# Late norms by GpSimd's power, another order around the first experts, and the output in halves

## The chip, the cores and the metric

The kernel runs on the 8 cores of one Trainium2 chip. Each core owns 512 of the 4096 rows and computes all else that it needs itself. The time is the device time of the slowest core, in microseconds (us). In the profile the engines are PE (TensorE), DVE (VectorE), ACT (ScalarE), POOL (GpSimd) and SP (SyncE, which issues the transfers).

## The reference, cut to what matters

```python
x = x + L0_gnn(layernorm(x), x2, adj)   # two branches of adj @ ., three layers each, merged
x = x + L0_ffn(layernorm(x)[None])[0]   # router, top half of the rows by weight, gelu MLP
x = x + L1_gnn(layernorm(x), adj)       # where(adj < 1, exp(-(1/adj - 1)**2 * 2), 0) @ (z @ W + B)
x = x + L1_ffn(layernorm(x)[None])[0]   # 8 experts, the best 2 of each row

def L1_ffn(x, Wg, bg, W1, b1, W2, b2):
    top, idx = top_k(x @ Wg.T + bg, 2)
    combine = sum(softmax(top)[..., None] * one_hot(idx, 8))
    for e in range(8):
        h = relu(x @ W1[e].T + b1[e])
        out = out + combine[..., e:e + 1] * (h @ W2[e].T + b2[e])
```

A layernorm is (x - mean) / sqrt(var + 1e-5) over 128 features.

## The kernel before

A row tile is 128 rows, a chunk is 4 tiles (512 rows), there are 8 chunks of all the rows, and chunk 0 is the core's own. Each engine has its own program, written out by hand, and runs it in order; semaphores tie them together. Large products are made in float32r from high and low parts: three matmuls (`split3`, the lines 1225 to 1227) stand for one. ScalarE makes the high part, VectorE or GpSimd the low one by a subtraction.

Up to about 480 us run the two products with `adj` and the first feed-forward net. After that:

- Late chunks. For each of the 8 chunks GpSimd adds state and net output (`with_ffn`, L483) into one of two buffers in turn, VectorE takes statistics (`stats_after`, L898), and `late_norm` (called for the chunks 4 to 6 together and for chunk 7) makes mean and variance (`moments`, 6 steps), the reciprocal root (`rsqrt`: 3 steps to start, 3 x 3 of Newton, L785 to L794), `shift` (L1044 to L1048) and `second_norm` (L1096 to L1099). `select` (L1103) then changes XU, ScalarE writes the normalised tile (L699), and TensorE multiplies it with the weights (`neighbours`, L1402), the core's own first half (h = 0, columns 0 to 255) ahead of its second. `residual_in` (L1410) stands ahead of the last tile of the first half. GpSimd's `place_ones` (a memset, then for each of two buffers a memset and two affine selects, L514 to L520) makes the ones by which a row of shares is spread over 128 partitions.
- The norm of each half. TensorE leaves x of the half in bank 6 (`weighted`, L1416). VectorE takes statistics, `rsqrt`, and z (L1134); TensorE transposes z (`normed_turn`, L1423); ScalarE makes zhi (L713), VectorE zlo (L1137), ScalarE zT (L715).
- The experts 0 and 1 in halves. For the first half `half_up` puts x @ W1 into the banks 1 to 4, ScalarE takes relu and high part of each of four blocks (`first_half`, L721, L723), GpSimd the low part (L529), and `half_down` multiplies by W2. `experts_in(1)`, the zhi of the second half, stands behind both `first_half` in ScalarE's program.
- From there on, for each expert: VectorE evicts three blocks (`hidden_full`, L1148) and ScalarE the fourth (`hidden_last`, L748); ScalarE makes the high parts (`hidden_high`, L739; L750); GpSimd makes three low parts (L539) and VectorE the fourth (`last_low`, L1156). `expert_share` (L1496) spreads the row of shares, ScalarE copies it (`share`, L757), and VectorE's `combine` takes bias, share and sum (L1194, L1198). The shares come from `choose` and `combine_weights` on VectorE, are transposed on TensorE (L1529) and copied on ScalarE (L768).
- The end. Sum and last term are added to bank 6 by transposing matmuls (L1548), VectorE copies bank 6 (L1219), and SyncE issues one transfer of 256 KB (L395).

Of the kernel before, what the change touches and what calls it, by code (L numbers as in the profile page):

```python
# [23 lines left out]
def build_program(nc, adj_tiles, x_in, x2_in, wpack_in, rows_in, moe_w1_in, moe_w2_in, sens_dram, parts_dram, out, cols, first_cols, rows):  # L24
# [54 lines left out]
    with ctx:  # L79
# [192 lines left out]

        msk_ready, ln_done, rec_done, q_ready, sens_ready = sem("msk_ready"), sem("ln_done"), sem("rec_done"), sem("q_ready"), sem("sens_ready")
        ones_col = sem("ones_col")

        cnt_ready, cnt_done = sem("cnt_ready"), sem("cnt_done")
        nmr_ready, xu_ready, z2_ready = sem("nmr_ready"), sem("xu_ready"), sem("z2_ready")
# [17 lines left out]
        def _(sp):  # L295
# [95 lines left out]
                load_weights(u)  # L391
            for q in range(E // EG):
                load_parts(w2hi, w2lo, 1, q, w2_in)
            sp.wait_ge(out_ready, 1)
            sp.dma_start(out_v, outt[:, :, :]).then_inc(stored, 16)  # L395
            sp.wait_ge(stored, 16)

        @block.gpsimd
        def _(pool):
# [104 lines left out]
            for f in range(NC):  # L504
                if f + 2 < NC:
                    zp_low(f + 2)
                if f >= 2:
                    with_ffn(f - 2)
            with_ffn(NC - 2)
            with_ffn(NC - 1)  # L510

            def place_ones():

# [8 lines left out]

            place_ones()

            for e in range(2):

                for k in range(HB):
                    pool.wait_ge(hhi_a, e * HB + k + 1)
                    pool.tensor_tensor(hlo[e][:, k, HALF[0]], hfull[e][:, k, HALF[0]], hhi[e][:, k, HALF[0]].bitcast(f32),  # L529
                                       ALU.subtract).then_inc(hlo_a, 1)  # L530

            for e in range(E):
                if e >= 2:
# [9 lines left out]
        def _(act):  # L543
# [185 lines left out]
            first_half(1)  # L729
            experts_in(1)  # L730

            def hidden_high(e):
                if e >= 2:

                    act.wait_ge(down2_done, e - 1)
                h = own_half(e)
                for k in range(KP):
# [25 lines left out]
            act.activation(pe2[:, :], pd[:, :], ACT.Exp).then_inc(exp_ready, 1)  # L763
            hidden_high(1)
            hidden_last(1)
            act.wait_ge(cT_done, 1)
            act.wait_ge(cT_cleared, 1)
            act.activation(cTs[0:2 * E, :], bank[7][0:2 * E, :], ACT.Copy).then_inc(cT_ready, 1)  # L768
            for e in range(E):
                if e >= 2:  # L770
                    share(e)
                if e + 2 < E:
                    hidden_high(e + 2)
                if e < 2:
                    share(e)
                if e + 2 < E:
                    hidden_last(e + 2)

        @block.vector
        def _(dve):  # L780
# [325 lines left out]
            def late_norm(f, end):  # L1106

                a, b = f * CT, end * CT
                for chunk in range(f, end):
                    stats_after(chunk)  # L1110
                dve.wait_ge(xa_used, b)
                moments(b - a, bnx, T + a)
                rsqrt(mv[:, T + a:T + b, 1], b - a, T + a)
                shift(T + a, b - a, a, b)
                second_norm(a, b)

# [8 lines left out]
                select(i)  # L1125


            for h in range(2):
                dve.wait_ge(t1_done, h + 1)
                stats(lambda k: bank[6][:, (h * HT + k) * D:(h * HT + k + 1) * D], HT)  # L1130
                rsqrt(mv[:, 0:HT, 1], HT)
                for k in range(HT):
                    t = h * HT + k
                    dve.tensor_scalar(z[:, t, :], bank[6][:, t * D:(t + 1) * D], mv[:, k, 0:1], rs_y[:, k:k + 1],  # L1134
                                      ALU.subtract, ALU.mult).then_inc(z3_ready, 1)
                dve.wait_ge(zhi_ready, h + 1)
                dve.tensor_tensor(zlo[:, HALF[h]], bank[(5, 7)[h]][:, HALF[h]], zhi[:, HALF[h]].bitcast(f32),  # L1137
                                  ALU.subtract).then_inc(zlo_ready, 1)

            def hidden_full(e):  # L1140
                if e >= 2:

                    dve.wait_ge(hlo_ready, KP * (e - 1))
                for k in range(KP):
# [28 lines left out]
            def combine_weights():  # L1173

                dve.wait_ge(exp_ready, 1)
                own.link(dve.tensor_scalar(ps1[:, :], pe2[:, :], 1.0, None, ALU.add))
                own.link(dve.reciprocal(prob[:, 0, :], ps1[:, :]))
                own.link(dve.tensor_tensor(prob[:, 1, :], pe2[:, :], prob[:, 0, :], ALU.mult))
                own.do(dve.tensor_tensor(hot[:, :, :], iota8[:, :, :], topf[:, :, 0:1].to_broadcast([P, CT, E]), ALU.is_equal))
                own.link(dve.tensor_tensor(comb[:, :, :], iota8[:, :, :], topf[:, :, 1:2].to_broadcast([P, CT, E]), ALU.is_equal))  # L1180
                own.do(dve.tensor_tensor(hot[:, :, :], hot[:, :, :], prob[:, 0, :].unsqueeze(2).to_broadcast([P, CT, E]), ALU.mult))
                own.link(dve.tensor_tensor(comb[:, :, :], comb[:, :, :], prob[:, 1, :].unsqueeze(2).to_broadcast([P, CT, E]), ALU.mult))
                own.link(dve.tensor_tensor(comb[:, :, :], comb[:, :, :], hot[:, :, :], ALU.add))
                own.link(dve.tensor_copy(combr[:, :, :], comb[:, :, :]))
                dve.tensor_copy(comb2[:, :, 0:E], combr[:, :, :].bitcast(f32)).then_inc(comb_ready, 1)
                dve.tensor_tensor(comb2[:, :, E:2 * E], comb[:, :, :], combr[:, :, :].bitcast(f32), ALU.subtract).then_inc(comb_ready, 1)

            def combine(e):
# [2 lines left out]
                dve.wait_ge(cb_ready, e + 1)  # L1191
                if e >= 2:
                    dve.wait_ge(acc_done, e - 1)
                dve.scalar_tensor_tensor(out=acc[:, :] if e == 0 else scaled[:, :], in0=bank[(5, 0)[e % 2]][:, :], scalar=wp[:, a:a + 1],  # L1194
                                         in1=cbs[e % 2], op0=ALU.add, op1=ALU.mult).then_inc(y_used, 1)
                if 0 < e < E - 1:
                    dve.wait_ge(y_used, e + 1)
                    dve.tensor_tensor(acc[:, :], acc[:, :], scaled[:, :], ALU.add).then_inc(acc_done, 1)  # L1198
# [3 lines left out]
            last_low(0)  # L1202
            hidden_full(1)
            combine_weights()
            last_low(1)
            hidden_full(2)
            combine(0)
            hidden_full(3)
            last_low(2)
            combine(1)  # L1210
            for e in range(2, E):
                if e + 2 < E:
                    hidden_full(e + 2)
                if e + 1 < E:
                    last_low(e + 1)
                combine(e)
            dve.wait_ge(final_done, 1)
            dve.wait_ge(pick_ready, 2)
            dve.tensor_copy(outt[:, :, :], bank[6][:, :].rearrange("p (t d) -> p t d", t=CT)).then_inc(out_ready, 1)  # L1219

        @block.tensor
        def _(pe):
# [216 lines left out]
            normed_turn(0)  # L1439
            neighbours(NC - 1, (1,)).then_inc(sum_done, 1)  # L1440

            def expert_up(e):
                pe.wait_ge(w1_in[e // EG], 32)
                for k in range(HB):

                    if k < KP:
                        pe.wait_ge(hfull_ready, KP * (e - 1) + k + 1)
# [21 lines left out]
            def half_down(e, h, blocks=range(HB)):  # L1469
# [2 lines left out]

                    pe.wait_ge(zT2_ready, 1)
                for k in blocks:
                    if h == 0:
                        pe.wait_ge(hlo_a, HB * e + k + 1)
# [47 lines left out]
            half_up(1, 1)  # L1524
            half_down(0, 1)
            expert_up(2)
            pe.wait_ge(comb_ready, 2)
            for t in range(CT):
                last = pe.transpose(bank[7][0:2 * E, t * P:(t + 1) * P], comb2[:, t, :], ident[:, :])  # L1529
            last.then_inc(cT_done, 1)  # L1530
            half_down(1, 1)
            expert_share(0)
            for e in range(1, E - 1):
                if e >= 2:
                    expert_share(e)
                if e + 2 < E:
                    expert_up(e + 2)
                if e < 2:
# [6 lines left out]
            for part, ready, steps in ((acc, acc_done, E - 2), (scaled, y_used, E)):  # L1545
                pe.wait_ge(ready, steps)
                for t in range(CT):
                    last = pe.matmul(bank[6][:, t * D:(t + 1) * D], part[:, t * P:(t + 1) * P], ident[:, :], start=False,  # L1548
                                     stop=part is scaled and t == CT - 1, skip_group_check=True)
            last.then_inc(final_done, 1)  # L1550


# [69 lines left out]
```

## Time and profile before

| | |
|---|---|
| median of 3 runs (lowest, highest) | 576.3 us (575.44, 577.03) |
| the profiled execution | 577.37 us, span of its slowest core 575.7 us, of the others 571.7 to 573.1 |
| TensorE's granted clock, by core | 0.990 to 0.997 of full speed |
| busy share of the span | PE 95%, DVE 73%, ACT 61%, POOL 31% |
| chain that ended last | PE 74%, DVE 12%, POOL 6%, ACT 3%, DMA 2%, issue 2% |

All times in a timeline are from the start of the span, on core 0, the slowest. A row gives the start, the length, the engine, the line of the kernel, the operation with output<-inputs, the shapes and the count; in brackets stands how long the engine was idle before, and what ended that. Matmuls overlap one another, so a TensorE row's length is more than the distance to the next.

### The profile page before, as it was taken

To read this page: it belongs to the slowest core of one execution; us is meant where nothing else is said; L and a number is where in the kernel's file an instruction comes from. 1 tells how busy PE (TensorE), PEld (TensorE's weight loads), DVE (VectorE), ACT (ScalarE), POOL (GpSimd) and SP (SyncE) were. 2 spreads that over 40 slices of the span, in tenths; PEclk is the share of its full clock that TensorE was granted. 3 is DMA by queue.
4 is the path that set the end of the run, shared out by engine and by line. 5 is a ranking of instruction groups with operands and counts; after the bars stand their busy time and mean duration, and the time that the engine had idled before them with its cause. 6 is when DMAs were issued, how large, how long until landed. Compare 5 with 4: busy or idle time off the path is not lost.

```text
span 575.7 us, 7130 instructions; the slowest of 8 cores (571.7 to 575.7 us)
## 1 busy us (share of the span) xinstructions
PE 546.9 (95%) x2461; PEld 438.0 (76%) x2461; DVE 419.8 (73%) x793; ACT 349.2 (61%) x513; POOL 178.1 (31%) x171
## 2 busy tenths in 40 slices
PE   2688989999999999999999999999999999999997
PEld 2476868888888888888888888888865666887785
DVE  3374966687768869777886966667659788938896
ACT  4567657568657657865765763455336766637663
POOL 4677940022031002203120220341203331306784
PEclk9979989999999999999999999999999999999999
DMA  8966867759986887997899697897049701930000
GB/s 213 353 187 219 245 230 223 237 184 308 286 275 248 269 288 194 302 293 234 272 294 277 214 307 227 214 272 242 4 149 313 268 1 36 281 124 1 2 1 18
DMA packets 36868, 119.53 MB, mean 208 GB/s; under 512 B 3936, under 2 KB 4704, under 8 KB 36704
## 3 DMA queue, kind: packets, MB, share of 16 engines
q1 hardware_dynamic: 36832, 119.08, 66.7%
q8 instruction: 19, 0.31, 0.2%
q14 instruction: 17, 0.14, 0.1%
HBM read 102.03 MB, written 17.04 MB: 207 GB/s over the span
## 4 chain that ended last, share of the span: by engine, by line
PE 74%; DVE 12%; POOL 6%; ACT 3%; DMA 2%; issue 2%; SPq 1%; DVEq 0%; ACTq 0%; POOLq 0%
PE bank L1225 22%; PE bank L1227 21%; PE bank L1226 21%; PE bank L1270 3%; PE bank L1303 2%; DMA raw<-adj_tiles_dram 2%; PE bank L1402 2%; DVE XU L1103 1%; ACT hT L557 1%; POOL gparts L458 1%; ACT ahi L567 1%; DVE rs_y L794 1%; POOL gparts L462 1%; PE bank L1260 1%; DVE hfull L1148 1%
## 5 line engine op out<-in xcount | busy, mean ns | idle before, releaser
L827 DVE TENSOR_TENSOR alo<-raw,ahi 128x1024 fp32r<-128x1024 f32 x128 | 167.6, 1316 | 106.6 <-ACT ahi L567 105.7
L1225 PE MATMUL bank<-ahi,xhi 128*128 128x512 f32 x512 | 204.9, 400 | 18.6 <-DVE alo L827 17.8
L567 ACT ACTIVATE ahi<-raw 128x1024 fp32r<-128x1024 f32 x128 | 134.9, 1058 | 129.4 <-PE bank L1227 117.2
L1226 PE MATMUL bank<-alo,xhi 128*128 128x512 f32 x512 | 201.8, 394 | 0.0
L1227 PE MATMUL bank<-ahi,xlo 128*128 128x512 f32 x512 | 201.2, 393 | 0.0
L1225 PEld LDWEIGHTS bank<-ahi,xhi 128*128 128x128 f32 x512 | 97.5, 190 | 41.8 <-DVE alo L827 19.5
L1226 PEld LDWEIGHTS bank<-alo,xhi 128*128 128x128 f32 x512 | 97.7, 191 | 20.8 <-issue 0.7
L1227 PEld LDWEIGHTS bank<-ahi,xlo 128*128 128x128 f32 x512 | 97.5, 190 | 21.0
L491 POOL TENSOR_TENSOR phi<-stage,cp 128x512 fp32r<-128x512 f32 x16 | 20.7, 1291 | 116.3 <-DMA stage<-moe_w_dram 116.3
L467 POOL TENSOR_SCALAR rs_v<-mv 128x4 f32<-128x4 f32 x7 | 2.5, 358 | 155.1 <-DVE mv L866 155.1
L539 POOL TENSOR_TENSOR hlo<-hfull,hhi 128x512 fp32r<-128x512 f32 (+1 forms) x24 | 31.6, 1345 | 12.3 <-ACT hhi L739 12.2
L1402 PE MATMUL bank<-wt,VM 128*128 128x256 f32 x128 | 28.6, 380 | 1.3 <-ACT VM L699 1.3
L1303 PE MATMUL bank<-hT,wp 128*128 128x512 f32 x64 | 29.5, 599 | 0.0
L493 POOL TENSOR_TENSOR plo<-stage,phi 128x512 fp32r<-128x512 f32 x16 | 27.9, 1743 | 1.3
L636 ACT ACTIVATE ms<-bank,wp 128x512 f32<-128x512 f32 x42 | 27.6, 674 | 1.1 <-PE bank L1227 1.1
L1402 PEld LDWEIGHTS bank<-wt,VM 128*128 128x128 f32 x128 | 23.9, 190 | 5.3 <-issue 2.3
L844 DVE SCALAR_TENSOR_TENSOR sens<-sens 128x1024 f32<-128x1024 f32 x16 | 25.1, 1570 | 0.0
L850 DVE SCALAR_TENSOR_TENSOR sens<-sens 128x1024 f32<-128x1024 f32 x16 | 25.1, 1567 | 0.0
L474 POOL TENSOR_TENSOR zp<-zT,zp 128x512 fp32r<-128x512 f32 x8 | 11.0, 1379 | 43.2 <-ACT zp L594 43.2
L914 DVE TENSOR_TENSOR mparts<-ms,mparts 128x512 fp32r<-128x512 f32 x28 | 22.1, 829 | 0.0
L603 ACT ACTIVATE hT<-bank,wp 128x512 f32<-128x512 f32 x32 | 19.9, 711 | 3.5 <-PE bank L1227 3.4
L557 ACT ACTIVATE hT<-XU,nmr,rs_y 128x128 f32<-128x128 f32 x32 | 13.1, 482 | 10.6 <-POOL nmr L426 10.6
(231 smaller groups left out, 805.2 us busy)
## 6 DMA issues: line engine op xcount, KB each, us to landing
raw<-adj_tiles_dram SPq DMA_DIRECT2D x128, 512.0 KB, 5.9
sens<-adj_tiles_dram SPq DMA_DIRECT2D x16, 512.0 KB, 7.4
sens_dram<-sens SPq DMA_DIRECT2D x16, 512.0 KB, 7.0
wt<-sens_dram SPq DMA_DIRECT2D x8, 1024.0 KB, 12.0
stage<-moe_w_dram SPq DMA_DIRECT2D x16, 256.0 KB, 6.3
parts_dram<-phi SPq DMA_DIRECT2D x16, 256.0 KB, 6.2
parts_dram<-plo SPq DMA_DIRECT2D x16, 256.0 KB, 6.8
w1hi<-parts_dram SPq DMA_DIRECT2D x4, 512.0 KB, 21.5
```

The source lines that it names most:

```text
L493: pool.tensor_tensor(lo, src, hi.bitcast(f32), ALU.subtract).then_inc(wlo_ready, 1)
L539: pool.tensor_tensor(hlo[e % 2][:, k, h], hfull[e % 2][:, k, h], hhi[e % 2][:, k, h].bitcast(f32), ALU.subtract).then_inc(hlo_ready, 1)
L567: act.activation(ahi[n % R1][:, :], raw[n % A1][:, :], ACT.Copy).then_inc(hi_ready, 1)
L636: act.activation(ms[:, b, :], bank[2 + b][:, :], ACT.Relu, bias=wp[:, a:a + 1]).then_inc(m_ready, 1)
L827: dve.tensor_tensor(alo[n % R1][:, :], raw[n % A1][:, :], ahi[n % R1][:, :].bitcast(f32), ALU.subtract).then_inc(lo_ready, 1)
L844: dve.scalar_tensor_tensor(out=sens[s][:, :], in0=sens[s][:, :], scalar=1.0, in1=sens[s][:, :], op0=ALU.is_lt, op1=ALU.mult).then_inc(msk_ ...
L850: dve.scalar_tensor_tensor(out=sens[s][:, :], in0=sens[s][:, :], scalar=2.0, in1=sens[s][:, :], op0=ALU.subtract, op1=ALU.mult).then_inc(q ...
L1225: pe.matmul(dst, whi, mhi, start=start, stop=False)
L1226: pe.matmul(dst, whi, mlo, start=False, stop=False)
L1227: return pe.matmul(dst, wlo, mhi, start=False, stop=stop)
L1303: pe.matmul(down_bank(f)[:, :], wp1[:, a:a + D], hidden(f)[:, k, :], start=k == 0, stop=k == HB - 1).then_inc(down_done, 1)
L1402: last = pe.matmul(bank[(2, 0)[h]][:, HALF[h]], VM[:, i * CT + t, :], wt[i][:, t, HALF[h]], start=i == 0 and t == 0, stop=i == NC - 1 and ...
```

## The change

In words:

- `late_norm` takes mean and variance by one `bn_aggr` for each tile. The reciprocal root is made by GpSimd in `late_scale`: an addition and a power of -0.5. Its call for the chunks 4 to 6 stands ahead of `with_ffn(7)` in GpSimd's program, that for chunk 7 behind it and ahead of `place_ones`.
- The norm of the second half has its root from GpSimd in the same way. GpSimd takes only block 0 of the first low parts of expert 0; VectorE takes the blocks 1 to 3, between its statistics and z.
- TensorE: `normed_turn(1)` and `half_up(0, 1)` come earlier, `half_down(1, 1)` ahead of the transposed shares, `expert_share(0)` between the third and fourth block of `expert_up(3)`. ScalarE has the first high part of expert 2 ahead of the copy of the transposed shares. VectorE has `last_low(1)` within `combine_weights`, and `last_low(2)` behind the first block of `hidden_full(3)`.
- The last `combine` runs in halves of 256 columns. ScalarE copies the second half of the residual to z at expert 2. The accumulating matmuls put the first half into bank 6 and the second into bank 2; ScalarE copies the first, VectorE adds bank 2 and z for the second, and each half has its own transfer.

```diff
+            sp.wait_ge(out_a_ready, 1)
+            sp.dma_start(out_v[:, 0:HT, :], outt[:, 0:HT, :]).then_inc(stored, 16)
             sp.wait_ge(out_ready, 1)
-            sp.dma_start(out_v, outt[:, :, :]).then_inc(stored, 16)
-            sp.wait_ge(stored, 16)
+            sp.dma_start(out_v[:, HT:CT, :], outt[:, HT:CT, :]).then_inc(stored, 16)
+            sp.wait_ge(stored, 32)
...
+            def late_scale(f, end):
+                s = slice(T + f * CT, T + end * CT)
+                pool.wait_ge(late_stat, end * CT - LATE)
+                own.link(pool.tensor_scalar(rs_v[:, s], mv[:, s, 1], EPS, None, ALU.add))
+                pool.tensor_tensor(rs_y[:, s], rs_v[:, s], mhalf[:, 0:1].to_broadcast([P, (end - f) * CT]), ALU.pow).then_inc(late_rs, end - f)
+
             with_ffn(NC - 2)
+            late_scale(LATE // CT, NC - 1)
             with_ffn(NC - 1)
+            late_scale(NC - 1, NC)
...
+            first_low(0, 0)
+            pool.wait_ge(half_stat, HT)
+            own.link(pool.tensor_scalar(rs_v[:, 0:HT], mv[:, 0:HT, 1], EPS, None, ALU.add))
+            pool.tensor_tensor(rs_y[:, 0:HT], rs_v[:, 0:HT], mhalf[:, 0:1].to_broadcast([P, HT]), ALU.pow).then_inc(half_rs, 1)
+            for k in range(HB):
+                first_low(1, k)
...
             hidden_high(1)
             hidden_last(1)
+            hidden_high(2, range(0, 1))
             act.wait_ge(cT_done, 1)
...
                 if e + 2 < E:
-                    hidden_high(e + 2)
+                    hidden_high(e + 2, range(e == 0, KP))
                 if e < 2:
                     share(e)
                 if e + 2 < E:
                     hidden_last(e + 2)
+                if e == 2:
+                    act.activation(z[:, HT:CT, :], bank[6][:, HALF[1]].rearrange("p (t d) -> p t d", t=HT), ACT.Copy).then_inc(res_ready, 1)
+            act.wait_ge(final_a, 1)
+            act.wait_ge(pick_ready, 2)
+            act.activation(outt[:, 0:HT, :], bank[6][:, HALF[0]].rearrange("p (t d) -> p t d", t=HT), ACT.Copy).then_inc(out_a_ready, 1)
...
-                moments(b - a, bnx, T + a)
-                rsqrt(mv[:, T + a:T + b, 1], b - a, T + a)
+                for t in range(T + a, T + b):
+                    dve.bn_aggr(mv[:, t, :], bnx[:, t, :]).then_inc(late_stat, 1)
+                dve.wait_ge(late_stat, b - LATE)
+                dve.wait_ge(late_rs, end - LATE // CT)
                 shift(T + a, b - a, a, b)
...
-                stats(lambda k: bank[6][:, (h * HT + k) * D:(h * HT + k + 1) * D], HT)
-                rsqrt(mv[:, 0:HT, 1], HT)
+                if h == 0:
+                    stats(lambda k: bank[6][:, k * D:(k + 1) * D], HT)
+                    rsqrt(mv[:, 0:HT, 1], HT)
+                else:
+
+                    for k in range(HT):
+                        own.do(dve.bn_stats(bn6[:, k, :], bank[6][:, (HT + k) * D:(HT + k + 1) * D]))
+                    own.wait()
+                    for k in range(HT):
+                        dve.bn_aggr(mv[:, k, :], bn6[:, k, :]).then_inc(half_stat, 1)
+                    dve.wait_ge(half_stat, HT)
+                    for k in range(1, HB):
+                        first_low(k)
+                    dve.wait_ge(half_rs, 1)
...
-                dve.scalar_tensor_tensor(out=acc[:, :] if e == 0 else scaled[:, :], in0=bank[(5, 0)[e % 2]][:, :], scalar=wp[:, a:a + 1],
-                                         in1=cbs[e % 2], op0=ALU.add, op1=ALU.mult).then_inc(y_used, 1)
+                for m, used in ((slice(0, CW), y_used),) if e < E - 1 else ((HALF[0], y_half), (HALF[1], y_used)):
+                    dve.scalar_tensor_tensor(out=acc[:, m] if e == 0 else scaled[:, m], in0=bank[(5, 0)[e % 2]][:, m], scalar=wp[:, a:a + 1],
+                                             in1=cbs[e % 2][:, m], op0=ALU.add, op1=ALU.mult).then_inc(used, 1)
...
             combine_weights()
-            last_low(1)
             hidden_full(2)
             combine(0)
-            hidden_full(3)
+            hidden_full(3, range(0, 1))
             last_low(2)
+            hidden_full(3, range(1, KP))
             combine(1)
...
+            dve.wait_ge(res_ready, 1)
             dve.wait_ge(final_done, 1)
             dve.wait_ge(pick_ready, 2)
-            dve.tensor_copy(outt[:, :, :], bank[6][:, :].rearrange("p (t d) -> p t d", t=CT)).then_inc(out_ready, 1)
+            dve.tensor_tensor(outt[:, HT:CT, :], bank[2][:, HALF[1]].rearrange("p (t d) -> p t d", t=HT), z[:, HT:CT, :], ALU.add).then_inc(out_ready, 1)
...
             half_down(0, 0)
+            normed_turn(1)
             half_down(1, 0, range(0, 2))
-            normed_turn(1)
+            half_up(0, 1)
             half_down(1, 0, range(2, HB))
-            half_up(0, 1)
             pe.wait_ge(zT2_ready, 2)
...
             expert_up(2)
+            half_down(1, 1)
             pe.wait_ge(comb_ready, 2)
             for t in range(CT):
                 last = pe.transpose(bank[7][0:2 * E, t * P:(t + 1) * P], comb2[:, t, :], ident[:, :])
             last.then_inc(cT_done, 1)
-            half_down(1, 1)
+            expert_up(3, range(0, 3))
             expert_share(0)
+            expert_up(3, range(3, HB))
...
+            pe.wait_ge(acc_done, E - 2)
+            pe.wait_ge(res_ready, 1)
+            final_add(acc, range(CT))
+            pe.wait_ge(y_half, 1)
+            final_add(scaled, range(HT)).then_inc(final_a, 1)
+            pe.wait_ge(y_used, E)
+            final_add(scaled, range(HT, CT)).then_inc(final_done, 1)
```

## Rows read from the trace of the kernel before

**Rows 1.** Waits, 478 to 576 us: engine line <- releaser: us, times, longest.
```profile
PE bank L1402 <- ACT VM L699: 1.3, 1, 1.3
...
PE bank L1529 <- DVE comb L1186: 0.8, 1, 0.8
...
PE bank L1423 <- DVE z L1134: 0.7, 1, 0.7
...
PE bank L1225 <- DVE hlo L1156: 0.4, 1, 0.4
```

**Rows 2.** TensorE's timeline, 502 to 506 us: start, length, instruction, [idle before <-releaser].
```profile
502.85 1.05 PE L1410 MATMUL bank<-XU,ident 128*128 128x128 f32 x8
...
505.17 3.69 PE L1402 MATMUL bank<-wt,VM 128*128 128x256 f32 x16 [1.26 <-ACT VM L699]
```

**Rows 3.** Timelines of VectorE, ScalarE and TensorE, 519 to 528 us.
```profile
519.63 0.57 DVE L792 SCALAR_TENSOR_TENSOR rs_t<-rs_y 128x2 f32<-128x2 f32 x1
...
523.02 0.42 ACT L723 ACTIVATE hhi<-hfull 128x256 fp32r<-128x256 f32 x1
...
524.66 0.39 ACT L713 ACTIVATE zhi<-bank 128x256 fp32r<-128x256 f32 x1 [1.23 <-PE bank L1423]
...
525.60 0.35 PE L1225 MATMUL bank<-zhi,w1hi 128*128 128x256 f32 x1 [0.26 <-issue]
...
527.10 0.95 PE L1522 MATMUL bank<-wp,zT 128*128 128x8 f32 x8
```

**Rows 4.** Timelines of TensorE, VectorE and ScalarE, 534 to 551 us.
```profile
534.98 0.60 PE L1529 MATMUL bank<-ident,comb 128*16 128x128 f32 x4 [0.84 <-DVE comb L1186]
...
535.17 2.06 DVE L1148 TENSOR_SCALAR hfull<-bank,wp 128x512 f32<-128x512 f32 x3
...
538.28 0.68 ACT L748 ACTIVATE hfull<-bank,wp 128x512 f32<-128x512 f32 x1
...
539.14 0.39 PE L1225 MATMUL bank<-zhi,w1hi 128*128 128x512 f32 x1
...
543.32 1.00 DVE L1198 TENSOR_TENSOR acc<-acc,scaled 128x512 f32<-128x512 f32 x1
...
543.48 0.39 PE L1496 MATMUL bank<-cTs,pick 128*128 128x512 f32 x1
...
550.35 2.07 DVE L1148 TENSOR_SCALAR hfull<-bank,wp 128x512 f32<-128x512 f32 x3 [0.52 <-PE bank L1227]
```

**Rows 5.** Timelines of VectorE and SyncE at the end.
```profile
572.23 0.69 DVE L1219 COPY outt<-bank 128x512 f32<-128x512 f32 x1 [1.26 <-PE bank L1548]
...
572.95 0.39 SPq L395 DMA_DIRECT2D out_dram<-outt  x1
```

**Rows 6.** VectorE's timeline, 491 to 504 us.
```profile
491.87 0.17 DVE L1044 SCALAR_TENSOR_TENSOR rs_v<-mv,rs_y 128x12 f32<-128x12 f32 x1
...
496.11 0.86 DVE L898 BATCH_NORM_STATS2 bnx<-x 128x6 f32<-128x128 f32 x4
...
497.08 0.16 DVE L805 TENSOR_TENSOR rs_t<-bnx 128x4 f32<-128x4 f32 x1
...
502.18 0.16 DVE L1044 SCALAR_TENSOR_TENSOR rs_v<-mv,rs_y 128x4 f32<-128x4 f32 x1
...
503.20 1.14 DVE L1103 SCALAR_TENSOR_TENSOR XU<-VM,sel,XU 128x128 f32<-128x128 f32 x4
```

**Rows 7.** GpSimd's groups by shape: busy us, mean ns of one, idle before.
```profile
L468 POOL TENSOR_TENSOR rs_y<-rs_v,mhalf 128x4 f32<-128x4 f32 x7 | 7.3, 1038 | 0.6
...
L424 POOL TENSOR_TENSOR rs_y<-rs_v,mhalf 128x8 f32<-128x8 f32 x3 | 5.8, 1935 | 0.2
```

**Rows 8.** GpSimd's timeline, 490 to 502 us.
```profile
490.51 1.31 POOL L483 TENSOR_TENSOR x<-XU,VM 128x512 f32<-128x512 f32 x1 [3.87 <-ACT VM L618]
...
497.03 0.53 POOL L517 MEMSET outt<- 128x512 f32 x1 [4.75 <-DVE bnx L898]
...
500.52 0.64 POOL L520 TENSOR_SCALAR_AFFINE_SELECT x<-x 128x512 f32<-128x512 f32 x1
```

More of the change, by code:

```diff
@@ L274, in build_program @@
         ones_col = sem("ones_col")
+        late_stat, late_rs = sem("late_stat"), sem("late_rs")
+        half_stat, half_rs = sem("half_stat"), sem("half_rs")
+        hlo_b, out_a_ready, final_a = sem("hlo_b"), sem("out_a_ready"), sem("final_a")
+        y_half, res_ready = sem("y_half"), sem("res_ready")
         cnt_ready, cnt_done = sem("cnt_ready"), sem("cnt_done")
@@ L523, in _, with first_low @@
             place_ones()
[L525 to L530, printed above, removed]
+            def first_low(e, k):
+                pool.wait_ge(hhi_a, e * HB + k + 1)
+                pool.tensor_tensor(hlo[e][:, k, HALF[0]], hfull[e][:, k, HALF[0]], hhi[e][:, k, HALF[0]].bitcast(f32),
+                                   ALU.subtract).then_inc(hlo_a, 1)
+            first_low(0, 0)
[4 more added lines that the diff above has]
+                first_low(1, k)
             for e in range(E):
@@ L730, in _, with hidden_high @@
             experts_in(1)
-            def hidden_high(e):
+            def hidden_high(e, blocks=range(KP)):
                 if e >= 2:
@@ L736, in hidden_high @@
                 h = own_half(e)
-                for k in range(KP):
+                for k in blocks:
                     act.wait_ge(hfull_ready, e * KP + k + 1)
@@ L1125, in _, with first_low @@
                 select(i)
+            def first_low(k):
+                dve.wait_ge(hhi_a, k + 1)
+                dve.tensor_tensor(hlo[0][:, k, HALF[0]], hfull[0][:, k, HALF[0]], hhi[0][:, k, HALF[0]].bitcast(f32),
+                                  ALU.subtract).then_inc(hlo_b, 1)
             for h in range(2):
                 dve.wait_ge(t1_done, h + 1)
-                stats(lambda k: bank[6][:, (h * HT + k) * D:(h * HT + k + 1) * D], HT)
-                rsqrt(mv[:, 0:HT, 1], HT)
+                if h == 0:
[11 more added lines that the diff above has]
+                    dve.wait_ge(half_rs, 1)
                 for k in range(HT):
@@ L1138, in _, with hidden_full @@
                                   ALU.subtract).then_inc(zlo_ready, 1)
-            def hidden_full(e):
+            def hidden_full(e, blocks=range(KP)):
                 if e >= 2:
                     dve.wait_ge(hlo_ready, KP * (e - 1))
-                for k in range(KP):
+                for k in blocks:
                     a = cols["moe_b1"][0] + HB * e + k
@@ L1183, in combine_weights @@
                 own.link(dve.tensor_tensor(comb[:, :, :], comb[:, :, :], hot[:, :, :], ALU.add))
+                last_low(1)
                 own.link(dve.tensor_copy(combr[:, :, :], comb[:, :, :]))
@@ L1440, in _, with expert_up @@
             neighbours(NC - 1, (1,)).then_inc(sum_done, 1)
-            def expert_up(e):
+            def expert_up(e, blocks=range(HB)):
                 pe.wait_ge(w1_in[e // EG], 32)
-                for k in range(HB):
+                for k in blocks:
                     if k < KP:
@@ L1474, in half_down @@
                 for k in blocks:
-                    if h == 0:
-                        pe.wait_ge(hlo_a, HB * e + k + 1)
+                    if h == 0 and e == 0 and k:
+                        pe.wait_ge(hlo_b, k)
+                    elif h == 0:
+                        pe.wait_ge(hlo_a, 1 if e == 0 else k + 2)
                     elif k < KP:
@@ L1535, in _ @@
                     expert_share(e)
-                if e + 2 < E:
-                    expert_up(e + 2)
-                if e < 2:
+                    if e + 2 < E:
+                        expert_up(e + 2)
+                else:
                     expert_share(e)
@@ L1542, in _, with final_add @@
                 expert_down(e + 1)
[L1545 to L1550, printed above, removed]
+            def final_add(part, tiles):
+                for t in tiles:
+                    last = pe.matmul(bank[6 if t < HT else 2][:, t * D:(t + 1) * D], part[:, t * P:(t + 1) * P], ident[:, :],
+                                     start=part is acc and t == HT, stop=part is scaled and t in (HT - 1, CT - 1), skip_group_check=True)
+                return last
+            pe.wait_ge(acc_done, E - 2)
[5 more added lines that the diff above has]
+            final_add(scaled, range(HT, CT)).then_inc(final_done, 1)
 def kernel(**inputs):
```

## The prediction

> **What bounds the kernel now.** I read the page first: TensorE is busy for 95% of the span at a granted clock of 0.99, so only what shortens TensorE's own stream or fills its idle time can move the end. Next comes the view of waits for the last 98 us, where all the edits lie; there TensorE stood still for four named reasons, 1.26, 0.84, 0.65 and 0.41 us long [rows 1]. Then the timelines of each engine around those places, to see which step is late next. The reader is to see in them: (a) TensorE finishes the residual matmuls at 503.90 and starts the last neighbour tile only at 505.17, behind VectorE's last norm [rows 2]; (b) the norm of the second half delays zhi, and the first expert matmul of that half starts at 525.60 [rows 3]; (c) the transposes of the expert weights start at 534.98 behind VectorE, after which everything runs expert by expert [rows 4]; (d) a copy of 0.69 us and a transfer issued at 572.95 close the span of 575.7 [rows 5].
>
> **Late norms by GpSimd.** For chunk 7 the twelve dependent VectorE steps of rsqrt and the six of moments go; four bn_aggr, one add and one pow come. Before: statistics at 496.11, the shift at 502.18, the selects from 503.20 to 504.34, and TensorE 0.83 us later [rows 2, 6]. Now the pow costs 1.04 us for 4 columns and 1.94 for 8 [rows 7], so by that slope 2.8 for the 12 columns of chunks 4 to 6 (an estimate) and 0.6 for the two of the half. I reckon 0.3 us for the add in front and 0.1 for each crossing between engines. The call for chunks 4 to 6 thus gives VectorE its result near 491.7, where it had its own at 491.87 [rows 6]: nothing won. Yet the addition for chunk 7, issued on GpSimd at 490.51 before and 1.31 long [rows 8], now stands behind that pow in GpSimd's queue, and the shift needs operands from the same memory port. It waits for it, to 493.0: the first late norm becomes 1.1 us later, and chunk 7's statistics start at 497.2. TensorE has chunks 4 to 6 of the first half between, and finishes them only at 502.85 [rows 2], so that is hidden; without that cover it would cost its 1.1 us. From 497.2: 0.87 statistics, 0.45 bn_aggr, 0.4 add and crossing, 1.04 pow, 0.1 crossing: 500.1. Then 1.02 of shift and second norm and 1.14 of selects (the distances of rows 6): 502.3. TensorE could start at 503.1, so its residual matmuls, ending at 503.90, decide: **the 1.26 goes wholly**, with 0.8 to spare.
>
> place_ones moves behind this pow, so GpSimd's two memsets and four affine selects (each 0.64, [rows 8]) run beside VectorE's selects. How they meet isn't shown. What is: a small VectorE step beside GpSimd's subtraction took 0.57 instead of 0.16 [rows 3, 6], while one with two tensor operands beside a memset took 0.16 [rows 6, 8]. The bounds: no lock (0), or two affine selects let in between the four selects (2 x 0.64 = 1.3, TensorE at 504.4, gain 0.8). I take 0, since the first affine select comes 1.2 us after the pow, when most steps are past. The ones end near 505, and the copies of them on ScalarE near 505.6, ahead of the first sum at 505.8. The Trainium skill (SBUF — State Buffer, two separate sides) says that the pair of ports is locked for a whole instruction, and against a two-input VectorE step only by a GpSimd step that reads SBUF. By it the memsets would cost nothing, as the row beside the memset bears out; a lock by every GpSimd step would add 1.05 and TensorE would still start by 504.2.
>
> **Second-half norm.** Nine Newton steps and three of the start leave VectorE; three low parts (256 wide, about 0.42 each) come, between bn_aggr and z. They wait for ScalarE's high parts, the fourth of which ends about 520.2, so z is ready by 521.6 instead of 524.2. GpSimd has its add and 0.6 of pow between two low parts, and the hlo parts of expert 1 wait for ScalarE anyway. But ScalarE's queue has first_half(1) ahead of zhi, and that ends at 523.44 [rows 3]. **So zhi comes at 523.45 instead of 524.66: 1.2 us, not 2.6.** half_up(0, 1) now stands ahead of half_down(1, 0, 2:4) and starts at 524.4; but six matmuls at 0.125 (twelve take the 1.50 from 525.60 to 527.10, [rows 3]) that used to fill the wait now come after it, 0.7. TensorE reaches the gate 0.5 earlier.
>
> **Expert order.** half_down(1, 1) (12 x 0.125 = 1.5) is moved ahead of the transposes; last_low(1) goes into the combine weights, 0.35 on their chain, so that these matmuls have their last operand. The 0.84 wait disappears, and the transposes are done at about 535.2, by which half_down(1, 1) is already behind: before the shares TensorE is 1.5 us ahead. Then comes what takes it back. expert_up(3, 0:3) needs VectorE's three evictions, 2.06 long and starting at 535.17 [rows 4]; they start at 534.6 now (0.5 for the gate, 0.4 for last_low no longer between, less 0.35), so the third is there at 536.65. The third block then takes 0.7, share(0) follows at 537.4, ScalarE copies it at 537.85 (in its queue ahead of hidden_last(2)), and hidden_last's relu starts 0.48 later and takes 0.68 [rows 4]: 539.0. expert_up(3)'s last block, at 539.14 before, starts at 539.06. **The 1.5 us have become 0.1 and an idle place of 1.4 us.** After it last_low(2) comes before two of three evictions, which removes the wait of 0.41; those two then come 0.65 later, and cb_ready for share(2) waits behind them on ScalarE, near 543.0 instead of the 543.48 at which share(2) ran. Here 0.4 is won. VectorE's sum, 1.00 beside GpSimd [rows 4], then starts beside the next GpSimd part and may be held 0.5, which reaches TensorE at the last block of expert_down(3) and would undo it. Bounds for this whole part 0 to -0.8 (0.1 and 0.41 and a little), I take -0.2. From expert 4 on TensorE sets the pace with 0.52 of slack on VectorE [rows 4]. The residual's copy (256 wide, 0.4) lies in ScalarE's idle time at expert 2; without that it would cost 0.4.
>
> **The end.** The last combine in halves frees nothing for TensorE: its eight accumulations take until 571.1, the time at which scaled is ready. final_add ends at 572.2 as before. Then VectorE adds 256 columns from PSUM, 0.42 instead of the copy of 0.69 [rows 5]: -0.27. The first half is copied by ScalarE and issued at about 572.2, and SP is busy 0.39 with it [rows 5], free for the second at 572.7. That one is half the size; from issue to the end of the span took 2.75 for the whole. Bounds for the transfer: 0 (all latency) to half of it less a latency nobody shows, which I cap at -0.5; I take -0.2. By the same page of the Trainium skill (the DMA setup-cost knee) a transfer has a fixed part of about 2 us and 436 GB/s on top; 128 KB less is then an estimated 0.3.
>
> **Sum.** -1.26 - 0.2 - 0.27 - 0.2 = -1.9. The profiled execution took 577.4 (span 575.7 and 1.7 around it) and becomes 575.5; it lies 1.1 above the median of the runs, 576.3, which becomes **574.4**. This kernel's measurement tells 0.3% (1.7 us) from no change.
>
> **Rivals.** *The expert waits go for good*: if ScalarE's copy of share(0) doesn't hold hidden_last and the bank evictions keep up, then 0.65, 0.84 and 0.41 [rows 1] all go: -1.26 - 1.9 - 0.5 = -3.7, 572.6. For it speaks that TensorE is 1.5 ahead at the transposes; against it the chain to 539.06 above. Chance 0.20. *The expert part gives nothing and the short transfer nothing*, for the lock takes part of the first wait too: -0.8 - 0 - 0.27 = -1.1, 575.2. Chance 0.27. *Slower, by the lock in the expert cadence*: VectorE's order is now out of step with GpSimd's low parts, and the sum or last_low is held by a further GpSimd part of 1.3 in each of the five sums from expert 2 to 6. Each step has 0.52 of slack [rows 4]; from there on every us counts on TensorE. Held 1.3 in five steps: 5 x 0.8 = 4.0, less 1.7: +2.3, 578.6. Against it: before, both already met in every step, and the slack was left over. Chance 0.08. The forecast has 0.45, with a range of its own of 573.6 to 575.0.
>
> **Range and chances.** 572.4 to 576.4: the first rival, the bounds of the lock, the transfer and the expert part, and half of the last. Faster by over 0.3% means under 574.6: the first rival and seven tenths of the forecast, 0.52. Within: the rest of it and the second rival, 0.40. Slower: 0.08.
>
> **What would show it.** Right: no wait of TensorE ahead of the last neighbour tile; zhi directly behind ScalarE's last first_half copy; no wait at the transposes but one of about 1.4 us on ScalarE's relu ahead of expert_up(3)'s last block; share(2) less than 0.5 earlier against the transposes' gain; the last VectorE step 0.4 long. Wrong: a TensorE start of the last tile after 504.0 on this clock, or an idle VectorE shorter than before in the steps of experts 3 to 6.

## The result, and the profile after

The changed kernel takes 573.93 us (median of 12 runs, 571.94 to 575.57) against 576.23 for the kernel before beside it: a ratio of 0.9956, 95% interval 0.9942 to 0.9971. The medians are 2.3 us apart; the ratio leaves out two slow runs of the kernel before (606.5 and 614.5 us) and makes it 2.5 us less (0.44%). 1.9 less and 574.4 us were forecast. The profiled execution took 575.16 us, the span of its slowest core (core 1) 573.4.

The first 500 us, which the change doesn't touch, differ by some us between cores and executions. So I read the gain from the **closing stretch**: the time from TensorE's first residual matmul (502.85 in [rows 2]) to the end of the span, on each core. It was 72.62 us before (median of the eight cores, 72.51 to 72.85) and is 70.49 after (70.44 to 70.55). The table gives TensorE's marks within it, in us from its start, each from the timelines of the eight cores and their median (for the kernels e2 to e10 see the experiments).

| mark on TensorE | before | after | e1 | e2 | e9 | e10 |
|---|---|---|---|---|---|---|
| last neighbour tile of the first half starts | 2.11 | 0.89 | 0.89 | 0.89 | 0.89 | 0.89 |
| second half's z transposed | 20.93 | 17.33 | 19.63 | 17.33 | 17.34 | 17.34 |
| gate | 24.06 | 22.15 | 22.76 | 22.14 | 22.14 | 21.33 |
| transposes of the shares | 31.92 | 30.08 | 30.61 | 29.51 | 29.51 | 28.70 |
| share(0) | 33.80 | 32.77 | 32.49 | 31.38 | 30.79 | 29.98 |
| share(2) | 40.42 | 38.43 | 39.12 | 38.02 | 37.36 | 36.54 |
| share(3) | 46.12 | 44.75 | 44.82 | 43.71 | 43.05 | 42.23 |
| TensorE's last matmul ends | 69.15 | 67.70 | 67.87 | 66.65 | 65.99 | 65.17 |
| end of the span | 72.62 | 70.49 | 71.36 | 69.44 | 68.79 | 68.02 |

The page after, engines and chain; VectorE has 11 us less work and GpSimd 8 more, which by itself says nothing of the time:

```profile
PE 546.1 (95%) x2461; PEld 437.5 (76%) x2461; DVE 408.9 (71%) x765; ACT 350.2 (61%) x515; POOL 186.0 (32%) x174
...
PE 79%; POOL 7%; ACT 5%; DVE 4%; issue 2%; DMA 2%; SPq 1%; DVEq 0%; ACTq 0%; POOLq 0%
```

TensorE's waits after, from 476 us on, which answer to [rows 1]. Of the four named there, those ahead of the last neighbour tile (1.26) and of the transposes of the shares (0.84) are gone, and the one on `last_low` fell from 0.41 to 0.24 and stands an expert later. The 0.65 ahead of the transposes of z is gone too, but the wait behind it, ahead of the first matmul of `half_up(0, 1)`, grew from 0.26 ([rows 3]) to 0.97. New is a wait of 1.4 on `hidden_last` (L768):

```profile
PE bank L1273 <- ACT hfull L768: 1.4, 1, 1.4
PE bank L1273 <- issue: 1.0, 1, 1.0
PE bank L1599 <- DVE acc L1245: 0.3, 1, 0.3
PE bank L1273 <- DVE hlo L1201: 0.2, 1, 0.2
```

The late norms after, timelines of GpSimd, VectorE and TensorE (these answer to [rows 2, 6, 8]):

```profile
489.02 2.29 POOL L520 TENSOR_TENSOR rs_y<-rs_v,mhalf 128x12 f32<-128x12 f32 x1
491.28 1.27 POOL L489 TENSOR_TENSOR x<-XU,VM 128x512 f32<-128x512 f32 x1
...
491.43 1.15 DVE L1070 SCALAR_TENSOR_TENSOR rs_v<-mv,rs_y 128x12 f32<-128x12 f32 x1 [2.89 <-POOL rs_y L520]
...
499.45 0.16 DVE L1070 SCALAR_TENSOR_TENSOR rs_v<-mv,rs_y 128x4 f32<-128x4 f32 x1 [1.55 <-POOL rs_y L520]
...
500.46 1.91 DVE L1129 SCALAR_TENSOR_TENSOR XU<-VM,sel,XU 128x128 f32<-128x128 f32 x4
...
503.80 1.46 PE L1450 MATMUL bank<-wt,VM 128*128 128x256 f32 x6
```

The reader sees the power of 12 columns (2.29 us), the addition behind it that holds VectorE's shift for 1.15, the four selects that take 1.91 instead of 1.14 beside the affine selects, and a last neighbour tile without a wait in brackets.

The second half and the first experts, timelines of ScalarE, TensorE and VectorE ([rows 3, 4]):

```profile
521.92 0.37 ACT L733 ACTIVATE zhi<-bank 128x256 fp32r<-128x256 f32 x1
...
522.84 0.36 PE L1273 MATMUL bank<-zhi,w1hi 128*128 128x256 f32 x1 [0.97 <-issue]
...
536.11 0.60 ACT L777 ACTIVATE ms<-bank 128x512 f32<-128x512 f32 x1 [0.50 <-PE bank L1546]
536.60 0.68 ACT L768 ACTIVATE hfull<-bank,wp 128x512 f32<-128x512 f32 x1
...
537.43 0.47 PE L1273 MATMUL bank<-zhi,w1hi 128*128 128x512 f32 x1 [1.35 <-ACT hfull L768]
...
542.20 1.25 DVE L1245 TENSOR_TENSOR acc<-acc,scaled 128x512 f32<-128x512 f32 x1
...
546.88 0.50 PE L1273 MATMUL bank<-hhi,w2hi 128*128 128x512 f32 x1 [0.24 <-DVE hlo L1201]
```

zhi follows ScalarE's last first_half copy with no wait, and TensorE has waited 0.97 for it. ScalarE's copy of share(0) stands ahead of its relu (L768), for which TensorE stands still 1.35 us; then the sum takes 1.25 and a later block waits 0.24.

And the end ([rows 5]), VectorE and SyncE:

```profile
570.73 0.42 DVE L1267 TENSOR_TENSOR outt<-bank,z 128x256 f32<-128x256 f32 x1 [1.19 <-issue]
...
570.63 0.39 SPq L399 DMA_DIRECT2D out_dram<-outt  x1
571.18 0.39 SPq L401 DMA_DIRECT2D out_dram<-outt  x1
```

From the last issue to the end of the span it is 573.4 - 571.18 = 2.2 us, where it was 575.7 - 572.95 = 2.75.

### The profile page after: what moved, and what is told of

Read it like the earlier page. It is cut to its first block, busy times and chain, and to the rows that moved or that the text cites. A ratio compares the mean times of both kernels' runs of the same rounds, so it can differ in the third digit from the quotient of the medians.

```text
span 573.4 us, 7118 instructions; the slowest of 8 cores (568.0 to 573.4 us)
## 1 busy us (share of the span) xinstructions
PE 546.1 (95%) x2461; PEld 437.5 (76%) x2461; DVE 408.9 (71%) x765; ACT 350.2 (61%) x515; POOL 186.0 (32%) x174
## 4 chain that ended last, share of the span: by engine, by line
PE 79%; POOL 7%; ACT 5%; DVE 4%; issue 2%; DMA 2%; SPq 1%; DVEq 0%; ACTq 0%; POOLq 0%
PE bank L1273 22%; PE bank L1275 21%; PE bank L1274 21%; PE bank L1450 5%; PE bank L1351 4%; PE bank L1318 3%; DMA raw<-adj_tiles_dram 2%; ACT hT L577 2%; ACT ahi L587 1%; POOL xlo L443 1%; POOL gparts L464 1%; POOL gparts L468 1%; PE bank L1308 1%; POOL rs_y L430 1%; DVE hfull L1193 1%
## 5 line engine op out<-in xcount | busy, mean ns | idle before, releaser
L497 POOL TENSOR_TENSOR phi<-stage,cp 128x512 fp32r<-128x512 f32 x16 | 26.2, 1639 | 110.3 <-DMA stage<-moe_w_dram 110.2
```

The source lines that it names most:

```text
L497: pool.tensor_tensor(hi, src, zero, ALU.add).then_inc(whi_ready, 1)
```

## The experiments

All are compared by the closing stretch, median of the eight cores unless said.

**e1, the late norms alone** (on the kernel before: `late_scale`, and `bn_aggr` and the waits in `late_norm`).

> The kernel before with the late norms' root by GpSimd alone. I measure the closing stretch, from the first residual matmul on TensorE to the end of the span: 72.6 us before and 70.5 after (medians of the eight cores). Theory (the sum adds up part by part): the wait of TensorE ahead of the last neighbour tile goes, 1.05 us on most cores, and nothing else changes: 71.4. Rival (the late norms' gain is given back in the next norm or at the experts): 72.0 or more.

Measured 71.36 (71.25 to 71.40). The wait is gone and nothing is given back: the last neighbour tile starts 1.22 us earlier and the end comes 1.26 earlier. On most cores the wait had been 1.05, on core 0 1.26.

**e2, the old expert order in the changed kernel.**

```diff
-            hidden_high(2, range(0, 1))
...
-                last_low(1)
...
             combine_weights()
+            last_low(1)
             hidden_full(2)
             combine(0)
-            hidden_full(3, range(0, 1))
+            hidden_full(3)
             last_low(2)
-            hidden_full(3, range(1, KP))
...
-            half_down(1, 1)
             pe.wait_ge(comb_ready, 2)
...
-            expert_up(3, range(0, 3))
+            half_down(1, 1)
             expert_share(0)
-            expert_up(3, range(3, HB))
```

> The changed kernel with the order of half_down(1, 1), expert_up(3), share(0), last_low(1), last_low(2) and the first high part of expert 2 put back as before; late norms, second-half norm and output stay changed. Theory: the new order trades two waits (0.84 and 0.41) for an idle place of 1.36 ahead of expert_up(3)'s last block and a held sum, and loses what it won; with the old order the 0.7 us that the second-half norm won at the gate stay whole: closing stretch 70.05, 0.4 us less than after. Rival (the new order pays for its waits): 70.9 to 71.7.

Measured 69.44, and a time of 573.3 us, ratio to the kernel before 0.9947 (0.9927 to 0.9967). The new order **costs 1.05 us**; it was expected to cost 0.4. The table says where: 0.41 of it stands at share(2), the other 0.6 arises between share(2) and share(3), 6.33 us apart in the changed kernel and 5.69 in e2. There VectorE's sum of expert 1 starts late and takes 1.25 (1.00 in e2), and TensorE waits for `last_low` behind it. The run puts the whole order back at once, so it doesn't price its single moves. With the old one TensorE's waits are back, and yet it ends earlier:

```profile
PE bank L1577 <- DVE comb L1230: 0.7, 1, 0.7
PE bank L1271 <- DVE hlo L1200: 0.4, 1, 0.4
```

The sum in e2, which in the changed kernel is the row of 1.25 at 542.20:

```profile
540.63 1.00 DVE L1243 TENSOR_TENSOR acc<-acc,scaled 128x512 f32<-128x512 f32 x1
```

**e3, ScalarE's hidden_last(2) ahead of its copy of share(0).**

```diff
+                if e == 0:
+                    hidden_last(2)
                 if e < 2:
                     share(e)
-                if e + 2 < E:
+                if 0 < e and e + 2 < E:
                     hidden_last(e + 2)
```

> The changed kernel with ScalarE's hidden_last(2) ahead of its copy of share(0). Theory A (the idle place of 1.36 is ScalarE's queue, but VectorE, which waits for share(0) before it evicts expert 3, is late next): the idle place shrinks to about 0.3, share(0)'s copy and all that VectorE does behind it come 0.6 later, share(2) waits for it, and the closing stretch stays at 70.5 to 71.0. Theory B (ScalarE's queue alone is the limit): 1.1 us less, 69.4.

Measured 71.09, 0.6 more than after. The wait of 1.35 fell to 0.25, but waits of 0.4 and 0.7 came behind it, the second ahead of share(2) on ScalarE's copy. Theory A holds, 0.1 above its upper end: the idle place was no cost of its own.

**e4, and VectorE evicts expert 3 before it waits for share(0).**

```diff
             hidden_full(2)
-            combine(0)
-            hidden_full(3, range(0, 1))
+            hidden_full(3)
             last_low(2)
-            hidden_full(3, range(1, KP))
+            combine(0)
```

> As the kernel with hidden_last(2) ahead of share(0), and VectorE evicts the three blocks of expert 3 and makes last_low(2) before it waits for share(0) in combine(0). VectorE had been idle 2.1 us there. Theory A: the evictions no longer stand behind the share, share(2) comes about 1.4 us earlier, and the closing stretch is 69.2 (1.3 less than after). Rival (the pace behind it is set by the lock between GpSimd and VectorE, which gives the time back by the fourth block of expert_down(3)): 70.3 or more.

Measured 70.66 on four cores (two of each die) and 72.16 on the other four; the time is 576.2 us, ratio 1.0007 (0.9988 to 1.0027). Neither theory had what decided. `expert_down(2)` waits for combine(0) to free its bank, and combine(0) now stands behind last_low(2): TensorE stood 1.44 us (on core 3 the first step of combine(0) ends at 534.92). On four cores its clock fell. Core 3, matmuls of 512 columns, and the clock (PEclk) by stretches of 2 us:

```profile
535.01 0.76 PE L1274 MATMUL bank<-hhi,w2hi 128*128 128x512 f32 x1 [1.44 <-issue]
535.58 0.63 PE L1275 MATMUL bank<-hlo,w2hi 128*128 128x512 f32 x1
...
539.18 0.39 PE L1276 MATMUL bank<-hhi,w2lo 128*128 128x512 f32 x1
```

```profile
534.00:536.00 2.00, 0.98 (x2) 0.83 (x3) 1.71 (x4) 1.97 (x5) 2.00 (x2) 0.74 0.00 0
536.00:538.00 2.00, 2.00 (x6) 1.60 (x5) 1.18 (x1) 0.30 (x1) 2.00 (x2) 0.50 0.00 0
538.00:540.00 2.00, 2.00 (x9) 1.61 (x9) 0.00 (x0) 0.16 (x1) 0.31 (x1) 0.91 0.04 8
```

The granted clock went from 1.00 to 0.50 (2.4 to 1.2 GHz); it was down by the first matmul behind the idle place, matmuls took 0.63 instead of 0.39, and that cost 1.5 us more. On core 0, with the same waits, it stayed at 1.00.

**e5, the power of chunk 7 twice** (its instruction once more ahead of itself, with a wait between).

> The changed kernel with GpSimd's power of chunk 7 made twice, 1.04 us and a semaphore more on the late norm's chain. Theory (TensorE's residual matmuls hide the chain, with about 0.6 us of slack: the first tile of chunk 7 is ready at 502.98 and the next matmul starts at 503.80, where the kernel before had 0.2 between the two): a wait of 0.4 to 0.6 comes back ahead of the last neighbour tile and the closing stretch is 71.0. Rival (no slack: the chain still sets the start): 71.6. If the cover is larger than I think: 70.5, no wait.

Measured 71.06. The wait is back, and the tile starts at 1.40 and not at 0.89:

```profile
502.95 3.69 PE L1452 MATMUL bank<-wt,VM 128*128 128x256 f32 x16 [0.34 <-ACT VM L721]
```

A chain 1.1 us longer (1.04 and the crossing) cost 0.57, so 0.5 to 0.6 us are slack (the tile starts 0.51 later behind selects that come 1.11 later: 0.6).

**e6, one transfer for both halves.**

```diff
             sp.wait_ge(out_a_ready, 1)
-            sp.dma_start(out_v[:, 0:HT, :], outt[:, 0:HT, :]).then_inc(stored, 16)
             sp.wait_ge(out_ready, 1)
-            sp.dma_start(out_v[:, HT:CT, :], outt[:, HT:CT, :]).then_inc(stored, 16)
-            sp.wait_ge(stored, 32)
+            sp.dma_start(out_v, outt[:, :, :]).then_inc(stored, 16)
+            sp.wait_ge(stored, 16)
```

> The changed kernel with the output's halves made as now, but one transfer of 256 KB behind both. Theory (half of the gain at the end is the shorter second transfer: from its issue to the span's end 2.22 us against 2.75 for the whole): closing stretch 71.0. Rival (the gain comes from the shorter last step on VectorE alone and the transfer is all latency): 70.5.

Measured 71.04: the output in two transfers is worth 0.55. Is it the size, or that the second transfer runs behind a first? The time from issue to landing tells them apart; first the one transfer of the kernel before, then both halves after (core 0 each):

```profile
DMA to landing us min/median/max: 2.3/2.3/2.3
DMA to landing us min/median/max: 1.8/1.9/1.9
```

Both halves, the first with nothing ahead of it too, land 0.4 to 0.5 us sooner than the whole. So it is the size.

**e7, half of half_down(1, 1) into the wait ahead of the transposes** (on e2).

```diff
+            half_down(1, 1, range(0, 2))
             pe.wait_ge(comb_ready, 2)
...
-            half_down(1, 1)
+            half_down(1, 1, range(2, HB))
```

> The kernel with the old expert order (closing stretch 69.45), and the first two blocks of half_down(1, 1) ahead of the transposes of the shares, where TensorE waits 0.70. Theory A (the chain VectorE's evictions of expert 2 -> ScalarE's high parts -> share(0)'s copy -> hidden_last(2) -> expert_up(3)'s last block is late next, 0.15 us behind TensorE): the wait goes, but the closing stretch falls by 0.2 at most, 69.3. Theory B (the wait is worth its length): 68.8.

Measured 69.47: nothing. share(0) came 0.6 earlier (30.79), and share(2) at 38.02 exactly as in e2, behind a new wait of 0.2 on `hidden_last`. The wait at the transposes was worth none of its 0.70 us.

**e8, ScalarE evicts the first block of expert 2** (on e7; its high part comes along).

```diff
             hidden_last(1)
+            act.wait_ge(up2_done, 2 * HB + 1)
+            act.wait_ge(hfull_ready, 2 * KP)
+            act.activation(hfull[0][:, 0, :], bank[1][:, :], ACT.Relu, bias=wp[:, cols["moe_b1"][0] + 2 * HB:cols["moe_b1"][0] + 2 * HB + 1]).then_inc(hfull_ready, 1)
+            hidden_high(2, range(0, 1))
             act.wait_ge(cT_done, 1)
...
-            hidden_full(2)
+            hidden_full(2, range(1, KP))
```

> As the kernel with the split half_down(1, 1), and ScalarE, idle for 2.5 us there, evicts the first block of expert 2 and makes its high part ahead of the copy of the transposed shares, so that VectorE has two evictions of 0.69 us to make and not three. Theory A (VectorE's chain behind the shares sets the pace): everything behind comes 0.6 us earlier, closing stretch 68.8. Theory B (the copy of share(0) and what ScalarE does behind it set the pace whoever evicts): 69.3 or more. Either way it should be faster than the changed kernel by 1.2 us or more.

Measured 69.79, 0.3 more than e7. The rival's "69.3 or more" has the number, but both theories missed what the early high part set off. GpSimd's low part started at once and held VectorE in the middle of the chain (timelines of the two):

```profile
529.58 1.27 POOL L559 TENSOR_TENSOR hlo<-hfull,hhi 128x512 fp32r<-128x512 f32 x1 [0.84 <-ACT hhi L759]
```

```profile
529.70 1.18 DVE L1234 COPY comb<-combr 128x32 f32<-128x32 f32 x1
530.80 0.18 DVE L1235 TENSOR_TENSOR comb<-comb,combr 128x32 f32<-128x32 f32 x1
```

**e9, the same without the lock.**

```diff
                 for k in range(KP):
+                    if e == 2 and k == 0:
+                        pool.wait_ge(comb_ready, 2)
                     pool.wait_ge(hhi_ready, e * KP + k + 1)
```

> As the kernel in which ScalarE evicts the first block of expert 2, with GpSimd's low part of that block held until the expert weights are done. In that kernel the low part, started early, held VectorE's copy within combine_weights for 1.18 us instead of 0.18 and put the transposes at 30.5 instead of 29.5 of the closing stretch. Theory (the lock of the shared memory port was the whole loss, and the stretch from the transposes to share(2) stays 7.85 long): closing stretch 68.8, 1.0 less than with the lock and 1.7 less than the changed kernel. Rival (GpSimd's later start holds last_low(2) and the sums instead): 69.5 or more.

Measured 68.79, time 572.57 us, ratio 0.9943 (0.9921 to 0.9966). VectorE's copy takes 0.18 again. A wait put into GpSimd's program won 1.0 us. Of these 0.3 had been lost in e8; against e7 both edits together win 0.7, and they win it between the transposes and share(2), 7.85 us here and 8.51 in e7.

**e10, zhi ahead of the fourth block of expert 1** (on e9).

```diff
             first_half(0)
-            first_half(1)
+            first_half(1, range(0, KP))
+            zhi_in(1)
+            first_half(1, range(KP, HB))
             experts_in(1)
```

> As that kernel, with ScalarE's zhi of the second half ahead of the fourth block of expert 1's first half. Theory (z is ready more than 1 us before ScalarE comes to zhi, so ScalarE's queue sets the start of half_up(0, 1)): everything from there is 0.6 to 0.8 earlier, closing stretch 68.1. Rival (the fourth block, now late, holds half_up(0, 1) or half_down(1, 0) as long): 68.7 or more.

Measured 68.02, and **570.91 us, ratio to the kernel before 0.9919 (0.9898 to 0.9939)**: the fastest kernel of this study, 2.5 us of closing stretch ahead of the changed one.

**e11, GpSimd's addition for chunk 7 ahead of its first power.**

```diff
-            late_scale(LATE // CT, NC - 1)
             with_ffn(NC - 1)
+            late_scale(LATE // CT, NC - 1)
```

> The changed kernel with GpSimd's addition for chunk 7 ahead of its power for the chunks 4 to 6. In the changed kernel the addition behind the power holds VectorE's shift for 1.15 us instead of 0.17, which nothing on TensorE feels. Theory (order in GpSimd's queue): the power now waits for the addition, which can't start before the net's last output near 490.4, so the first late norm comes about 2 us later, and of these 0.6 us are hidden: closing stretch 71.8, with a wait of 1.2 or so ahead of the last neighbour tile. Rival (all of it stays hidden as the 1.15 was): 70.5.

Measured 72.19, the tile's start at 2.50 behind a wait of 1.44:

```profile
504.36 3.69 PE L1450 MATMUL bank<-wt,VM 128*128 128x256 f32 x16 [1.44 <-ACT VM L719]
```

The shift no longer took 1.15 but 0.17, and still VectorE's selects of chunk 7 came 2.2 us later: 0.24 us ahead of the first residual matmul (501.86 on this core), where the changed kernel has them 2.45 ahead (500.46 against 502.91).

```profile
501.62 1.91 DVE L1129 SCALAR_TENSOR_TENSOR XU<-VM,sel,XU 128x128 f32<-128x128 f32 x4
```

2.2 less 0.6 of slack (e5) makes 1.6, by which the tile starts later (2.50 against 0.89); the end comes 1.7 later. So the order that the change has, power first, is the right one, although it meets the lock.

## Why the forecast held, step by step

The forecast time, 574.4, was near the measured one. The first term held; in the middle a gain was put too low and a cost too low, and they cancelled; the last term was 0.3 too small.

- **Late norms: -1.26 forecast, -1.26 measured (e1).** That they agree to the hundredth is luck: 1.26 was the wait on core 0, where the tile now starts 1.43 earlier, and the measured 1.26 is a median over cores of which most had waited 1.05. The power of 12 columns was put at 2.8 and took 2.29: the 1.94 for 8 columns in [rows 7] is the mean of three, of which one took 2.47 and the others 1.67, and the slope from 1.04 to 1.67 leads to 2.3. The shift was held by the addition as described, yet the first late norm came only 0.5 later, not 1.1; the four selects were held 0.77 by the affine selects where I had chosen 0 out of 0 to 1.3. All of that lay in the cover; the slack is 0.6 (e5) where I had 0.8.
- **The Trainium skill's rule** (SBUF — State Buffer, two separate sides: the shared port pair is held for a whole instruction, against a two-input step only by a GpSimd step that reads SBUF) fits: the shift's steps ran in 0.16 beside the memsets from 499.3 on, and the selects slowed beside the affine selects.
- **Second-half norm: the zhi step was right, its worth was not.** zhi did wait for ScalarE's queue (e10 moves it and gains 0.8), and the gate came 0.6 earlier (22.76 in e1, 22.14 in e2) for 0.5 forecast. But from the gate to the transposes another 0.5 fell away: 7.85 us in e1, 7.37 in e2. I had carried the gate's gain unchanged to the shares. VectorE's difference of the top scores, right behind the gate, had been held by GpSimd's low parts of expert 0, which now end before it; in e1 and in the changed kernel:

```profile
524.04 2.11 POOL L549 TENSOR_TENSOR hlo<-hfull,hhi 128x256 fp32r<-128x256 f32 x3 [3.01 <-ACT hhi L749]
...
525.52 0.66 DVE L1179 TENSOR_TENSOR pd<-top 128x4 f32<-128x4 f32 x1
```

```profile
524.49 2.12 POOL L559 TENSOR_TENSOR hlo<-hfull,hhi 128x256 fp32r<-128x256 f32 x3 [1.67 <-ACT hhi L759]
...
526.69 0.17 DVE L1212 TENSOR_TENSOR pd<-top 128x4 f32<-128x4 f32 x1
```

  The term "TensorE reaches the gate 0.5 earlier", carried to the shares as 0.5, should have been 1.1 (share(2) 39.12 in e1 and 38.02 in e2).
- **Expert order: the mechanism was right, the sign of the whole was not seen.** The idle place forecast as 1.4 us measured 1.35, share(0)'s copy stands ahead of it as described, the held sum came (1.25), and the block of expert_down(3) waited. But against 1.1 from the norm the order costs 1.05 (e2), which in the sum stood as 0.3 against 0.5. So both terms missed, and it is luck that they cancel: together they were forecast as -0.2 and measure -0.07 (share(3): 44.82 in e1, 44.75 after). Of "the 1.5 us have become 0.1 and an idle place of 1.4" the idle place was right, but e3 shows that it wasn't what the order costs.
- **The end: -0.47 forecast, -0.80 measured** (share(3) to the end: 26.54 in e1, 25.74 after). The last step's -0.27 came (0.42 for 0.69). The shorter transfer was taken at 0.2 within 0 to 0.5 and gives 0.55 (e6), 0.05 outside. The estimate of 0.3 from the Trainium skill (SBUF — State Buffer, the DMA setup-cost knee) was too low as well.
- The sum: -1.26 - 0.07 - 0.80 = -2.13, the difference of the stretches. The time fell by 2.3 to 2.5; the rest is within the interval. The rival that all expert waits go for good did not happen: ScalarE's copy held `hidden_last`, and where it didn't (e3) other waits came. A lock that costs in every step was not seen either, since from share(3) to share(6) each step keeps its 5.7 us in all kernels; in one step, from share(2) to share(3), the new order does cost 0.6.

## What to carry to other kernels

A wait of the bound engine is worth its length only if the chain that ended it isn't the same that ends the next one: e7 filled 0.70 us and won nothing, e2 brought two waits back and won 1.05. Follow the chain (here VectorE's evictions, ScalarE's copies, the next block) and shorten that, and look where a step's queue has something ahead of it that nobody waits for; e10 did so and gained 0.8. When work moves to GpSimd or becomes ready earlier there, look up which small VectorE steps then run beside it: holding GpSimd back by one wait was worth 1.0 us (e9 against e8).

## What I had not expected of the hardware

- A copy of 32 columns on VectorE took 1.18 us instead of 0.18 beside one GpSimd subtraction of 1.27 (e8): a price that depends on the other engine's instruction, not on its own.
- With the same waits TensorE's granted clock fell to 0.50 on four cores and stayed at 1.00 on four (e4), 1.5 us apart. Why these four, I can't say. The idle places of 1.35 us (after) and 1.44 us (e11) left it at 1.00 on all eight cores.
- A transfer of 128 KB lands 0.4 to 0.5 us sooner than one of 256 KB, and the output in halves takes 0.55 us off the end (e6).
